# Cosine products of the filter on ScalarE, two batches' convolution taps after the first additions, and an odd copy ahead of a rounding

## The chip, the cores and the metric

The kernel runs on one core of one Trainium2 chip. The metric is the device time of one execution in microseconds; the time before is the median of three runs. The engines are TensorE (PE in the profile), VectorE (DVE), ScalarE (ACT), GpSimd (POOL) and SyncE (SP, which issues loads and stores). Each works through its own list of instructions in order, and they wait for each other through semaphores.

## What is computed

One transformer block on `x` of 4 batches, 512 tokens and 128 channels, with shifts and scales made from a conditioning vector. Cut to what matters here:

```python
h = layernorm(x) * (1 + ca) + sa
res = conv3(h @ w_in.T + b_in)            # 3 groups of 128 channels: x0, x1, v; taps along the tokens
filt = hyena_filter(...)                  # 2 filters (ORDER), 128 channels, 512 long
for n in range(2):
    y = irfft(rfft(v, 1024) * rfft(filt[n], 1024))[..., :512]
    v = y * x_n
x = x + ga * (v.T @ w_out.T + b_out)
h = layernorm(x) * (1 + cb) + sb
x = x + gb * moe(h)                       # 32 experts in 16 pairs, 6 chosen per token, one shared
```

## The kernel before

The long convolutions are done as matrix products with tables of cosines and sines. A forward transform has two halves in frequency (`kt` 0 and 1, `NK` = 2), and each half comes as a sum over even tokens and a sum over odd tokens, in two PSUM banks of 128x512. ScalarE copies the odd bank to the tile `odd` (`copy_odd`, L513), and VectorE's `fold` writes their difference and their sum (L764, L765) to the two banks. Products of fp32 are made in three matmuls of rounded parts (L971 to L973): `hi` is a rounded copy that ScalarE writes, `lo` the rest, which VectorE or GpSimd subtracts.

The filter is transformed first (`filter_forward`, banks 7, 6 and 3, 2). `rotate(kt)` turns its folded spectrum by an angle per frequency: for each of two sides, `filt_c` and `filt_s` are multiples by the cosine (L776, L777) plus multiples by the sine (L778, L779), on 128x256 each.

Then come four steps (`STEPS`): order `s // 2`, and two of the four batches (`step_batches(s)`: batches 0, 1 in steps 0 and 2, batches 2, 3 in steps 1 and 3). One step goes like this:

- TensorE turns `v` to tokens (`to_tokens`, L1056, in banks 0 and 1), ScalarE rounds them (`split_tokens`, L518, `tok_hi`), VectorE subtracts (L785, `tok_lo`).
- TensorE transforms (`step_forward`, banks 5, 4 and 3, 2), ScalarE copies the odd part, VectorE folds, multiplies by the filter (`multiply_spectra`, L797, L798), and adds (`add_products`, L805, L806).
- GpSimd makes sums and differences of the two sides (L425, L426), ScalarE rounds them (`split_spectra`, L535, `y_hi`), GpSimd subtracts (L430, `y_lo`).
- TensorE transforms back (`back`, banks 6 and 7), and VectorE's `gate` (L812) multiplies by the gate `x_n` and writes the next `v`. The gates of step `s - 1` stand on VectorE between the second folding and the second multiplication of step `s`.

The convolution's taps: TensorE projects group and batch number `m` to a bank (`project`, L1021; `conv_bank(m)`: 2 to 5 for `v`'s four batches, 6 and 7 or 0 and 1 for the gates), ScalarE writes the middle tap with its bias (L495), and VectorE adds the outer taps (`outer_taps(m)`, L754, L756), which raises `v_done` for `m` below 4 and `gates_done` above.

The order on every engine is written out by hand. VectorE before the steps:

```python
            for m in range(B):
                outer_taps(m)
            for b in range(HB):
                split_tokens(0, b)
            for kt in range(NK):
                if kt:
                    dve.wait_ge(filt_done, 2 * kt)
                fold(kt, FILTER_EVEN[kt])
                rotate(kt)
            dve.wait_ge(filt_done, 2 * NK)
            dve.wait_ge(ga_done, B)
```

`ga_done` is raised by GpSimd for each batch, after `x[:, b] = x[:, b] + ga * b_out` (L398). That is the end of a row of operations on `ga` (L387 to L398) that starts once `h_lo_done` is raised (VectorE, L747). The tile `y` of the steps lies over `ga`.

## Time and profile before

| | us |
|---|---|
| median of three runs | 307.75 (307.15 to 308.2) |
| profiled execution, time | 309.02 |
| profiled execution, span from first to last instruction | 307.2 |
| TensorE busy | 254.7 (83%) |
| VectorE busy | 235.6 (77%) |
| GpSimd busy | 167.6 (55%) |
| ScalarE busy | 149.8 (49%) |

The mean granted TensorE clock is 0.95 of full speed. The span lacks what lies around the first and last instruction, 1.8 us here. In what follows a row of a timeline is: start, duration, engine, line, operation, what it writes and reads, the shape and how many were merged; in brackets the idle time of the engine before it and what ended it. Durations of neighbours on one engine overlap by about 0.1 us, so a step's cost is read from start to start. The stretch from 36 to 112 us holds the filter's second half and the four steps; residual, routing and experts follow.

### The profile page before, as it was taken

How to read it: one execution, taken by the hardware profiler on the slowest of the kernel's cores; microseconds unless marked ns; L12 is line 12 of the kernel's file. 1: busy time of each engine (PE TensorE's matmuls, PEld its weight loads, DVE VectorE, ACT ScalarE, POOL GpSimd, SP SyncE). 2: the span in 40 equal slices, each digit the busy share in tenths (PEclk: the TensorE clock that was granted, in tenths of full speed). 3: DMA queues.
4: the chain of work that ended last, by engine and by line, in shares of the span. 5: the costliest groups of instructions: out<-in, count | busy, mean ns of one | idle time of the engine just before them, and what ended most of it. 6: DMA issues, size and time to landing. Idle time of an engine off the chain costs nothing.

```text
span 307.2 us, 4360 instructions
## 1 busy us (share of the span) xinstructions
PE 254.7 (83%) x1258; PEld 205.5 (67%) x1258; DVE 235.6 (77%) x543; ACT 149.8 (49%) x272; POOL 167.6 (55%) x136
## 2 busy tenths in 40 slices
PE   2778938698998762957979899989899999999993
PEld 0643937486987761945757668858588888888871
DVE  1896996999898969685999856999956676567660
ACT  1435631655435222752474785453556545555551
POOL 0300995766777785250644565455566565665662
PEclk9999986979999967788799999999999999999999
DMA  6793003000010103004631237246239544336501
GB/s 176 230 418 124 2 0 102 0 3 0 2 53 0 53 0 102 0 9 103 165 109 61 85 72 163 71 126 146 78 85 162 151 138 125 98 127 145 137 9 34
DMA packets 17994, 28.17 MB, mean 92 GB/s; under 512 B 3155, under 2 KB 7828, under 8 KB 17462
## 3 DMA queue, kind: packets, MB, share of 16 engines
q1 hardware_dynamic: 17398, 23.73, 29.7%
q0 software_dynamic: 576, 4.19, 3.6%
q8 instruction: 9, 0.15, 0.2%
q14 instruction: 11, 0.09, 0.1%
HBM read 26.61 MB, written 1.31 MB: 91 GB/s over the span
## 4 chain that ended last, share of the span: by engine, by line
POOL 30%; DVE 27%; issue 22%; PE 11%; ACT 4%; DMA 3%; POOLq 1%; SPq 0%; DVEq 0%; ACTq 0%
POOL act_lo L449 21%; PE bank L971 2%; DVE y L797 2%; DVE bank L798 2%; PE bank L973 2%; PE bank L972 2%; DVE act L930 2%; POOL even_odd L425 2%; DVE masked L848 2%; POOL x L398 2%; POOL even_odd L426 1%; DVE y L806 1%; PE bank L1012 1%; DMA pos_t<-in_pos_t 1%; DVE bank L765 1%
## 5 line engine op out<-in xcount | busy, mean ns | idle before, releaser
L449 POOL TENSOR_TENSOR act_lo<-act,act_hi 128x512 fp32r<-128x512 f32 x68 | 87.9, 1294 | 74.8 <-ACT act_hi L620 74.4
L930 DVE TENSOR_TENSOR act<-bank,pair_weights 128x512 f32<-128x512 f32 x64 | 44.1, 688 | 29.8 <-PE bank L973 23.1
L971 PE MATMUL bank<-tok_hi,w_lo 128*128 128x512 f32 (+1 forms) x136 | 55.9, 411 | 4.1 <-DVE act L934 4.1
L634 ACT ACTIVATE bank<-bank 128x512 f32<-128x512 f32 x64 | 37.2, 581 | 37.5 <-PE bank L973 37.3
L620 ACT ACTIVATE act_hi<-act 128x512 fp32r<-128x512 f32 x68 | 42.5, 625 | 26.3 <-DVE act L934 25.9
L973 PE MATMUL bank<-tok_hi,w_hi 128*128 128x512 f32 (+1 forms) x136 | 54.2, 399 | 0.0
L972 PE MATMUL bank<-tok_lo,w_hi 128*128 128x512 f32 (+1 forms) x136 | 54.0, 397 | 0.0
L934 DVE TENSOR_TENSOR act<-bank,act 128x512 f32<-128x512 f32 x64 | 44.3, 691 | 6.9 <-ACT bank L634 2.6
L971 PEld LDWEIGHTS bank<-tok_hi,w_lo 128*128 128x128 f32 x136 | 26.1, 192 | 11.7 <-DVE act L934 6.2
L971 PE MATMUL bank<-act_hi,w_lo 128*128 128x512 f32 x68 | 28.6, 420 | 3.6 <-POOL act_lo L449 3.3
L973 PEld LDWEIGHTS bank<-tok_hi,w_hi 128*128 128x128 f32 x136 | 25.9, 190 | 6.1
L972 PEld LDWEIGHTS bank<-tok_lo,w_hi 128*128 128x128 f32 x136 | 26.1, 192 | 5.4
L971 PE MATMUL bank<-tok_hi,fwd_lo 128*128 128x256 f32 x64 | 20.1, 315 | 11.5 <-DVE filt_s L779 6.5
L973 PE MATMUL bank<-act_hi,w_hi 128*128 128x512 f32 x68 | 27.1, 398 | 0.0
L972 PE MATMUL bank<-act_lo,w_hi 128*128 128x512 f32 x68 | 26.9, 395 | 0.0
L971 PEld LDWEIGHTS bank<-tok_hi,fwd_lo 128*128 128x128 f32 x64 | 13.5, 212 | 14.5 <-DVE filt_s L779 6.7
L535 ACT ACTIVATE y_hi<-even_odd 128x512 fp32r<-128x512 f32 x16 | 10.1, 632 | 25.4 <-POOL even_odd L425 20.8
L425 POOL TENSOR_TENSOR even_odd<-y 128x512 f32<-128x512 f32 x8 | 10.3, 1293 | 21.1 <-DVE y L806 21.0
L971 PEld LDWEIGHTS bank<-act_hi,w_lo 128*128 128x128 f32 x68 | 12.9, 189 | 11.1 <-POOL act_lo L449 8.7
L430 POOL TENSOR_TENSOR y_lo<-even_odd,y_hi 128x512 fp32r<-128x512 f32 x16 | 20.2, 1290 | 0.0
L971 PE MATMUL bank<-inv_hi,y_lo 128*128 128x256 f32 x64 | 19.9, 311 | 0.0
L972 PE MATMUL bank<-tok_lo,fwd_hi 128*128 128x256 f32 x64 | 19.3, 302 | 0.0
(151 smaller groups left out, 537.6 us busy)
## 6 DMA issues: line engine op xcount, KB each, us to landing
pair_weights<-comb_rows SPq DMA_DIRECT2D x128, 128.0 KB, 3.1
w_stage<-in_w_experts SPq DMA_DIRECT2D x8, 384.0 KB, 3.2
x<-in_x SPq DMA_DIRECT2D x4, 256.0 KB, 5.8
fwd_hi<-in_fwd_hi POOLq DMA_DIRECT2D x1, 1024.0 KB, 5.3
fwd_lo<-in_fwd_lo POOLq DMA_DIRECT2D x1, 1024.0 KB, 7.1
inv_hi<-in_inv_hi POOLq DMA_DIRECT2D x1, 1024.0 KB, 9.8
inv_lo<-in_inv_lo POOLq DMA_DIRECT2D x1, 1024.0 KB, 12.3
out<-x SPq DMA_DIRECT2D x4, 256.0 KB, 2.4
```

Source lines behind the costliest of these rows:

```text
L398: gp.tensor_tensor(x[:, b], x[:, b], ga[:, b].unsqueeze(1).to_broadcast([P, NJ, D]), ALU.add).then_inc(ga_done, 1)
L425: gp.tensor_tensor(even_odd[:, 0], y[:, kt, 0], y[:, kt, 1], ALU.add).then_inc(even_odd_done, 1)
L430: gp.tensor_tensor(y_lo[:, slot(s, kt), par], even_odd[:, par], y_hi[:, slot(s, kt), par].bitcast(F32), ALU.subtract).then_inc(y_lo_done, 1)
L449: gp.tensor_tensor(act_lo[:, half_slot(u)], act[:, u % USLOTS], act_hi[:, half_slot(u)].bitcast(F32), ALU.subtract).then_inc(act_lo_done, 1)
L535: sc.activation(y_hi[:, slot(s, kt), par], even_odd[:, par], ACT.Copy).then_inc(y_hi_done, 1)
L620: sc.activation(act_hi[:, half_slot(u)], act[:, u % USLOTS], ACT.Copy).then_inc(act_hi_done, 1)
L634: sc.activation(gate[:] if u < PAIRS else silu_shared[:], gate[:], ACT.Silu).then_inc(silu_done, 1)
L930: ve.tensor_tensor(act[:, u % USLOTS], bank[UP_BANKS[u % USLOTS]][:], pair_weights[:, u % WSLOTS], ALU.mult).then_inc(gated_done, 1)
L934: ve.tensor_tensor(act[:, u % USLOTS], bank[GATE_BANKS[u % USLOTS]][:], act[:, u % USLOTS], ALU.mult).then_inc(act_done, 1)
L971: te.matmul(dst, sl, mh, start=start, stop=False)
L972: te.matmul(dst, sh, ml, start=False, stop=False)
L973: return te.matmul(dst, sh, mh, start=False, stop=stop)
```

## The change

It has three parts.

1. The cosine products of `rotate` go to ScalarE (`by_cosine`), eight activations of 128x256 with a scale per partition, behind the second odd copy and ahead of the first weight splits. VectorE waits for each side's pair (`cos_done`) and adds the sine products.
2. VectorE does the outer taps of batches 0 and 1 only ahead of the filter; those of batches 2 and 3 come after the first additions of step 0. The token splits of batches 2 and 3 on VectorE move from between step 0's first multiplication and addition to between its second ones. Step 0's transforms go to the filter's banks (7, 6 and 3, 2) and wait for `filt_done` 2 and 4. Before, they used 5, 4 and 3, 2 and waited for `v_done` 4 and for `filt_done` 4. Now all four `v_done` are waited for in step 1.
3. On ScalarE the first odd copy of steps 2 and 3 comes ahead of the rounding of the last spectrum of the step before, as it already does in step 1.

```diff
@@ -103,7 +103,7 @@
 
         GATE_BANKS, UP_BANKS = (0, 1, 4), (2, 3, 5)
         FILTER_ODD, FILTER_EVEN = (7, 3), (6, 2)
-        STEP_ODD, STEP_EVEN = (5, 3), (4, 2)
+        STEP_ODD, STEP_EVEN = ((7, 3),) + 3 * ((5, 3),), ((6, 2),) + 3 * ((4, 2),)
         banks = ctx.enter_context(nc.psum_tensor("bank", [P, 8, 512], F32))
         bank = [banks[:, i] for i in range(8)]
 
@@ -231,6 +231,7 @@
                              "prod_done"))
         y_done, even_odd_done, y_hi_done, y_lo_done, inv_mm = (
             sem(n) for n in ("y_done", "even_odd_done", "y_hi_done", "y_lo_done", "inv_mm"))
+        cos_done = sem("cos_done")
         logits_copied, tables_done = sem("logits_copied"), sem("tables_done")
         attn_mm, x1_done, h2_done, h2_hi_done, h2_lo_done, logits_mm, scores_done, comb_done, comb_tr, comb_t_done = (
             sem(n) for n in ("attn_mm", "x1_done", "h2_done", "h2_hi_done", "h2_lo_done", "logits_mm", "scores_done",
@@ -278,6 +279,11 @@
         def step_batches(s):
 
             return range(HB * (s % 2), HB * (s % 2) + HB)
+
+        def filter_parts(folded, side):
+
+            return [folded[:, side, i * HW:(i + 1) * HW].rearrange("p (n d) -> p n d", n=ORDER)
+                    for i in ((0, 1), (1, 0))[side]]
 
         def slot(s, kt):
 
@@ -522,6 +528,19 @@
             for b in range(HB):
                 split_tokens(0, b)
             copy_odd(1, bank[FILTER_ODD[1]])
+            def by_cosine(kt):
+
+                act_e.wait_ge(folded_done, 2 * kt + 2)
+                folded = banks[:, FILTER_EVEN[kt]:FILTER_EVEN[kt] + 2]
+                for side in range(2):
+                    hc, hs = filter_parts(folded, side)
+                    i = 2 * kt + side
+                    cos = consts[:, 4 + i:5 + i]
+                    sc.activation(filt_c[:, :, i], hc, ACT.Copy, scale=cos).then_inc(cos_done, 1)
+                    sc.activation(filt_s[:, :, i], hs, ACT.Copy, scale=cos).then_inc(cos_done, 1)
+
+            for kt in range(NK):
+                by_cosine(kt)
             for q in range(EARLY_CHUNKS):
                 split_weights(q)
 
@@ -540,16 +559,13 @@
                         split_tokens(s, b)
                     for m in step_projections(s):
                         project(m)
-                if s == 1:
-                    copy_odd(NK + NK * s, bank[STEP_ODD[0]])
+                copy_odd(NK + NK * s, bank[STEP_ODD[s][0]])
                 if s:
                     split_spectra(NK * s - 1)
-                if s != 1:
-                    copy_odd(NK + NK * s, bank[STEP_ODD[0]])
                 if s == 0:
                     for b in step_batches(1):
                         split_tokens(1, b)
-                copy_odd(NK + NK * s + 1, bank[STEP_ODD[1]])
+                copy_odd(NK + NK * s + 1, bank[STEP_ODD[s][1]])
                 if s < 2:
                     for m in step_projections(s):
                         project(m)
@@ -768,13 +784,11 @@
             def rotate(kt):
 
                 folded = banks[:, FILTER_EVEN[kt]:FILTER_EVEN[kt] + 2]
-                two = lambda a: a.rearrange("p (n d) -> p n d", n=ORDER)
                 for side in range(2):
-                    hc, hs = (two(folded[:, side, i * HW:(i + 1) * HW]) for i in ((0, 1), (1, 0))[side])
+                    hc, hs = filter_parts(folded, side)
                     i = 2 * kt + side
-                    cos, sin, neg = (consts[:, 4 * a + i:4 * a + i + 1] for a in (1, 2, 3))
-                    ve.tensor_scalar(filt_c[:, :, i], hc, cos, None, ALU.mult)
-                    link(ve.tensor_scalar(filt_s[:, :, i], hs, cos, None, ALU.mult))
+                    sin, neg = (consts[:, 4 * a + i:4 * a + i + 1] for a in (2, 3))
+                    dve.wait_ge(cos_done, 2 * i + 2)
                     ve.scalar_tensor_tensor(filt_c[:, :, i], hs, sin, filt_c[:, :, i], ALU.mult, ALU.add)
                     ve.scalar_tensor_tensor(filt_s[:, :, i], hc, neg, filt_s[:, :, i], ALU.mult,
                                             ALU.add).then_inc(filt_done, 1)
@@ -788,7 +802,7 @@
             def multiply_spectra(s, kt):
 
                 n, q = s // 2, NK * s + kt
-                folded = banks[:, STEP_EVEN[kt]:STEP_EVEN[kt] + 2]
+                folded = banks[:, STEP_EVEN[s][kt]:STEP_EVEN[s][kt] + 2]
                 shape = [P, 2, 2 * HB, D]
                 tiles = lambda a: a.rearrange("p i (r d) -> p i r d", d=D)
                 f = lambda a: a[:, n, 2 * kt:2 * kt + 2].unsqueeze(2).to_broadcast(shape)
@@ -801,7 +815,7 @@
 
                 dve.wait_ge(prod_done, NK * s + kt + 1)
                 quarter = lambda a: a.rearrange("p side (i c) -> p (side i) c", i=2)
-                dst, src = quarter(y[:, kt]), quarter(banks[:, STEP_EVEN[kt]:STEP_EVEN[kt] + 2])
+                dst, src = quarter(y[:, kt]), quarter(banks[:, STEP_EVEN[s][kt]:STEP_EVEN[s][kt] + 2])
                 ve.tensor_tensor(dst[:, 0:4:3], dst[:, 0:4:3], src[:, 1:3], ALU.subtract)
                 ve.tensor_tensor(dst[:, 1:3], dst[:, 1:3], src[:, 0:4:3], ALU.add).then_inc(y_done, 1)
 
@@ -865,7 +879,7 @@
                                         weight_sum[:, at].unsqueeze(2).to_broadcast([P, NJ, E]), ALU.mult,
                                         ALU.mult).then_inc(comb_done, 1)
 
-            for m in range(B):
+            for m in range(HB):
                 outer_taps(m)
             for b in range(HB):
                 split_tokens(0, b)
@@ -880,16 +894,19 @@
                 for kt in range(NK):
                     if NK * s + kt:
                         dve.wait_ge(y_done, NK * s + kt)
-                    fold(NK + NK * s + kt, STEP_EVEN[kt])
+                    fold(NK + NK * s + kt, STEP_EVEN[s][kt])
 
                     if s and kt == NK - 1:
                         for b in step_batches(s - 1):
                             gate(s - 1, b)
                     multiply_spectra(s, kt)
-                    if s + kt == 0 or (1 <= s < STEPS - 1 and kt == NK - 1):
+                    if s < STEPS - 1 and kt == NK - 1:
                         for b in step_batches(s + 1):
                             split_tokens(s + 1, b)
                     add_products(s, kt)
+                    if s + kt == 0:
+                        for m in range(HB, B):
+                            outer_taps(m)
                     if (s, kt) in ((0, 1), (1, 0)):
                         for m in step_projections(s):
                             outer_taps(m)
@@ -1064,11 +1081,11 @@
                 for kt in range(NK):
                     if s:
                         pe.wait_ge(y_done, NK * (s - 1) + kt + 1)
-                    elif kt:
-                        pe.wait_ge(filt_done, 2 * NK)
+                    if s == 1:
+                        pe.wait_ge(v_done, B)
                     else:
-                        pe.wait_ge(v_done, B)
-                    forward(bank[STEP_EVEN[kt]], bank[STEP_ODD[kt]], kt, lambda t: (tok_hi[:, t, b:b + HB], tok_lo[:, t, b:b + HB]))
+                        pe.wait_ge(filt_done, 2 * kt + 2)
+                    forward(bank[STEP_EVEN[s][kt]], bank[STEP_ODD[s][kt]], kt, lambda t: (tok_hi[:, t, b:b + HB], tok_lo[:, t, b:b + HB]))
 
             def back(s, b):
```

## Rows read from the trace of the kernel before

**Rows 1.** The chain of waits from 36 to 112 us: start, duration, what.
```profile
41.64 4.94 POOL x L398 x4
...
81.90 0.59 ACT odd L513
```

**Rows 2.** GpSimd's timeline: the first operation on `ga`, and a weight split.
```profile
30.96 1.94 POOL L387 TENSOR_SCALAR ga_sign<-ga 128x512 f32<-128x512 f32 x1 [17.35 <-DVE h_lo L747]
...
116.22 3.56 POOL L407 TENSOR_TENSOR w_lo<-w_stage,w_hi 128x768 fp32r<-128x768 f32 x2
```

**Rows 3.** VectorE's timeline: filter, steps, and the statistics after them.
```profile
37.69 0.69 DVE L764 TENSOR_TENSOR bank<-bank,odd 128x512 f32<-128x512 f32 x1
...
42.53 0.70 DVE L764 TENSOR_TENSOR bank<-bank,odd 128x512 f32<-128x512 f32 x1
...
47.38 0.70 DVE L764 TENSOR_TENSOR bank<-bank,odd 128x512 f32<-128x512 f32 x1
...
48.71 1.22 DVE L797 TENSOR_TENSOR y<-bank,filt_c 128x1024 f32<-128x1024 f32 x1
...
53.29 1.29 DVE L785 TENSOR_TENSOR tok_lo<-bank,tok_hi 128x512 fp32r<-128x512 f32 x2 [2.21 <-ACT tok_hi L518]
...
60.73 0.74 DVE L754 SCALAR_TENSOR_TENSOR gates<-bank,cols,gates 128x511 f32<-128x511 f32 x1
...
63.62 0.69 DVE L764 TENSOR_TENSOR bank<-bank,odd 128x512 f32<-128x512 f32 x1
...
72.75 1.29 DVE L812 TENSOR_TENSOR v<-bank,gates 128x512 f32<-128x512 f32 x2
...
73.95 1.21 DVE L797 TENSOR_TENSOR y<-bank,filt_c 128x1024 f32<-128x1024 f32 x1
...
76.22 1.27 DVE L785 TENSOR_TENSOR tok_lo<-bank,tok_hi 128x512 fp32r<-128x512 f32 x2
...
82.61 0.70 DVE L764 TENSOR_TENSOR bank<-bank,odd 128x512 f32<-128x512 f32 x1 [1.03 <-ACT odd L513]
...
114.37 0.81 DVE L678 TENSOR_SCALAR var_eps<-mv 128x4 f32<-128x4 f32 x1
...
115.73 0.16 DVE L686 SCALAR_TENSOR_TENSOR newton<-newton,var_eps 128x4 f32<-128x4 f32 x1
...
116.32 1.71 DVE L686 SCALAR_TENSOR_TENSOR newton<-newton,var_eps 128x4 f32<-128x4 f32 x1
```

**Rows 4.** ScalarE's timeline: token roundings and the filter's second odd copy.
```profile
34.49 1.11 ACT L518 ACTIVATE tok_hi<-bank 128x512 fp32r<-128x512 f32 x2
...
39.07 0.60 ACT L513 ACTIVATE odd<-bank 128x512 f32<-128x512 f32 x1 [3.46 <-DVE bank L765]
...
74.28 1.19 ACT L518 ACTIVATE tok_hi<-bank 128x512 fp32r<-128x512 f32 x2 [1.62 <-PE bank L1056]
```

**Rows 5.** ScalarE by line and shape: xcount, busy us, mean ns, idle before.
```profile
L478 ACT ACTIVATE decay<-rows,consts 128x256 f32<-128x256 f32 x4 | 1.7, 496 | 0.0
```

**Rows 6.** TensorE's timeline: transforms, projections, way back and transposes.
```profile
47.40 0.58 PE L971 MATMUL bank<-tok_hi,fwd_lo 128*128 128x256 f32 x1 [6.48 <-DVE filt_s L779]
...
65.33 1.88 PE L1021 MATMUL bank<-h_t,w_in_t 128*128 128x512 f32 x4
...
66.64 0.68 PE L971 MATMUL bank<-inv_hi,y_lo 128*128 128x256 f32 x1
...
77.55 0.39 PE L971 MATMUL bank<-tok_hi,fwd_lo 128*128 128x256 f32 x1 [0.99 <-DVE tok_lo L785]
...
89.74 1.34 PE L1056 MATMUL bank<-ident,v 128*128 128x128 f32 x8 [0.53 <-DVE v L812]
```

**Rows 7.** By microsecond: busy of PE, PEld, DVE, ACT, POOL; granted clock, DMA, GB/s.
```profile
44.00:45.00 1.00, 0.00 (x0) 0.00 (x0) 0.96 (x3) 0.52 (x1) 1.00 (x2) 0.63 0.00 0
...
61.00:62.00 1.00, 1.00 (x7) 1.00 (x8) 0.96 (x2) 0.00 (x0) 0.99 (x1) 0.66 0.06 16
...
64.00:65.00 1.00, 1.00 (x8) 1.00 (x7) 0.97 (x3) 0.22 (x1) 1.00 (x2) 0.63 0.00 0
```

## The prediction

> **What bounds the kernel now.** I read the chain of waits first, for the stretch of filter and convolution steps (36 to 112 us), because all the edited code runs there. Two things stand in it. GpSimd's four additions `x += ga` are on the chain up to 41.64 + 4.94 = 46.58 us, and from there on the chain is mostly VectorE, with ScalarE's copy of the odd half in it at 81.90 us [rows 1]. GpSimd's own timeline says where those additions come from: a serial row of operations that begins at 30.96 us, when VectorE's `h_lo` is done, and which the diff does not touch [rows 2].
>
> VectorE's timeline comes next. The reader is to see starts: the filter's two foldings at 37.69 and 42.53, the first folding of step 0 at 47.38 (0.8 us after GpSimd's 46.58, so that wait costs nothing now), a wait of 2.21 us before 53.29 for ScalarE's `tok_hi`, step 1's first folding at 63.62, and a wait of 1.03 us before 82.61 for the odd copy [rows 3]. Step 3 repeats step 2's pattern, with the same wait. So VectorE bounds this part, with three short waits. The timelines of ScalarE [rows 4] and TensorE [rows 6] say what follows what, and the table by microsecond gives the granted clock [rows 7].
>
> The line of this change is therefore: when does VectorE begin step 0, how long until step 1's first folding (47.38 to 63.62, 16.24 us now), and what do the two later copies give back.
>
> **Filter: two batches' taps and the cosine products leave VectorE.** Two batches of taps are 63.62 - 60.73 = 2.89 us [rows 3]. They stood ahead of the token splits. But a split cannot start before ScalarE's `tok_hi`, whose pair ends at 34.49 + 1.11 = 35.60 [rows 4]. So the second split ends near 36.3, and the first folding starts at 36.35 in place of 37.69: 1.34 us earlier, not 2.89.
>
> Each rotation is now eight instructions in 42.53 - 37.69 = 4.84 us less the folding's 48.71 - 47.38 = 1.33, so 0.44 each [rows 3]. Four of them go to ScalarE. No row has ScalarE multiplying 128x256 out of PSUM. The nearest has the same shape and one per-partition scale: 0.50 us [rows 5]. From below it is an odd copy of twice the size (0.60) less half of it, 0.3; from above, that 0.60 itself [rows 4]. I take 0.50, and 0.40 from start to start, since a pair of 0.60 copies takes 1.11. Working: the second odd copy starts 1.38 after the folding starts (37.69 to 39.07), at 37.73; it holds the queue for 0.51; the four products end at 38.74, 39.14, 39.54 and 39.94; VectorE's last two sine additions run from 40.0 to 40.87. The second folding is at 40.9, its products end at 42.28 + 3 x 0.40 + 0.50 = 43.98, and the filter is done at 44.9 (now 47.38).
>
> **But step 0 does not begin there.** The unchanged line after the rotations waits for all four of GpSimd's additions, since `y` lies over `ga`. They end at 46.58 [rows 1], and nothing ahead of them moves [rows 2]. Step 0's first folding starts at 46.63: **-0.75 us**, and 1.7 us of what was saved is spent waiting. This wait also covers the unknown ScalarE price: at 0.3 or 0.6 a product the filter ends between 43.5 and 45.6, still ahead of 46.58. Step 0's transforms in banks 7, 6 and 3, 2 wait for the rotations; the first then runs from 40.9, the second from about 44.9, both beside the same wait. One takes a quarter of 11.66 us, 2.9 [rows 6]; if the first ran wholly at 1.2 GHz, at most 5.8, and its output would be there at 46.7, just when it is wanted. Behind ScalarE's eight products stand two weight splits and the next odd copy; they too are done before 46.6.
>
> The Trainium skill, page "ScalarE: Activation LUTs", section "Rules for kernel authors", speaks against this edit: multiplications belong on VectorE, which can be up to about three times faster. The row says 0.50 against VectorE's 0.44 in fp32. By the rule taken at its limit a product would cost 1.5 us and the filter would be late; that is a rival below, by the row it is nothing.
>
> **Step 0 and the moved taps.** From 46.63: folding 1.33, multiplications 2.37 (48.71 to the begin of the idle time, 53.29 - 2.21 = 51.08), additions 1.20 (as two 128x512 operations, 72.75 to 73.95), so 51.53. Now come the two batches' taps, **+2.89**, to 54.42. The old wait for `tok_hi`, **-2.21**, is gone. What is late next: ScalarE's order in step 0 is odd copy, the two token splits of batches 2 and 3, then the second odd copy. Those splits need transposes, which need these very taps. Before, the taps were long over. So the second odd copy, ready in itself since about 48, is queued behind them: last tap 54.50, `tok_hi` 0.84 later (a gate that ends at 72.75 + 0.69 = 73.44 is followed by `tok_hi` at 74.28 [rows 3, 4]), 55.34; odd copy 0.51 later and 0.60 long, 56.45; folding 0.12 after it (81.90 + 0.59 to 82.61 [rows 1, 3]), 56.57. That is a **new wait of 2.15 us** on VectorE. Then folding 1.33, multiplications 2.27 (73.95 to 76.22), splits 1.20, additions 1.20, taps 2.89: step 1's first folding at 65.46 against 63.62, **+1.84**. (-0.75 + 2.89 - 2.21 + 2.15 = +2.08; the rest, -0.24, is steps that butt without a semaphore between them.)
>
> **Step 1's transforms are later too.** They need the token splits, which moved from 53.29 to 60.17. TensorE can start at 60.17 + (77.55 - 76.22) = 61.50 (now its first half ran long before 63.62). Transforms of a step and the way back take 11.66 us (77.55 to 89.74 - 0.53), two projections 66.64 - 65.33 = 1.31 [rows 6]: 74.47 at 2.4 GHz. VectorE wants the second batch's result at 65.46 + (72.75 - 63.62) + 0.60 = 75.19, so at full clock TensorE is hidden. But it stands nearly idle from about 56.5 to 61.5. In this trace the granted clock fell to 0.50 near 44.3, with TensorE idle from 47.40 - 6.48 = 40.92, and TensorE worked at 0.50 from 61.3 to 64.7 [rows 6, 7]; 0.50 is 1.2 GHz, 1.00 is 2.4. 3.4 us at the lower level costs 1.7: 76.17, gate at 76.2 in place of 73.35, **+2.85**. Bounds: none of it low (+1.84), or twice as long, 6.8 us (3.4 lost, +4.5).
>
> **Odd copy ahead of the rounding, steps 2 and 3.** The copy's source is ready near 79.2 (half of the transforms from 77.55), so VectorE's 1.03 us before 82.61 goes. But the same step's gate needs the way back, which ends at 89.21, while the second gate starts now at 89.74 - 0.06 - 0.69 + 0.60 = 89.6 [rows 6]. It can come only 0.3 earlier; then TensorE is late. Two steps: **-0.6**, bounds 0 and -2.06. The roundings behind the copy wait for GpSimd's sums, which follow the last additions at 77.4 + 1.2 and take 1.3 (to about 80), when the copy, 0.60 from 79.2, is over: they lose nothing.
>
> **Sum.** +2.85 - 0.6 = +2.25. After the steps, residual, routing and experts hang serially on the last additions and move with them. The profiled execution took 309.02 us (span 307.2 and 1.8 around it), 1.27 above the median; 309.02 + 2.25 = 311.3 in its terms, and on the median 307.75 + 2.25 = **310.0**.
>
> **Rivals.** What this kernel's measurement can tell from no change is about 0.3%, 306.8 to 308.7.
> *The clock stays at 2.4 GHz* in step 1's transforms: VectorE bounds, +1.84 - 0.6 = +1.24, 309.0. For it: few transposes and projections run at 53 to 56; against it: the pause of 5 us is longer than the 3.4 from 40.92 to 44.3 [rows 6, 7]. 0.16.
> *The clock stays low twice as long*: +4.5 - 0.6 = +3.9, 311.6. 0.10.
> *The odd copies pay in full*, if the way back is not the bound: +2.85 - 2.06 = +0.8, 308.5. The 0.53 pause in front of 89.74 speaks against it. 0.07.
> *GpSimd's additions end with the filter* at 44.9 because VectorE reads less: the tokens and with them TensorE come 1.7 earlier, +0.55, 308.3. Nothing ahead of them is shorter; 0.03.
> *Faster: the statistics miss GpSimd's weight split.* `newton` costs 1.71 at 116.32 while GpSimd splits weights from 116.22, and 0.16 at 115.73; two such, and 0.81 at 114.37 [rows 2, 3]: 1.55 x 2 + 0.65 = 3.75 us. If they came apart, 2.25 - 3.75 = -1.5, 306.25. It decides if VectorE gains over 1.3 us on GpSimd there; both hang on the same additions, so 0.04.
> *ScalarE's product costs three times as much* (the page's rule): products end at 38.24 + 3 x 1.39 + 1.49 = 43.9, then 51.9, filter at 52.8, 6.2 later than 46.63: +8.4, 316. 0.02.
> The change doing nothing is no case: order and banks differ by construction. The forecast has 0.58.
>
> **Numbers.** 308.2 to 311.7: from the GpSimd case to the long low clock, leaving out under 2 in 10. Faster 0.07 (the collision, and a little for what I did not see), same 0.13, slower 0.80.
>
> **What would show it.** Right: VectorE idle about 1.7 us until GpSimd's `x`, and about 2 us before step 0's second folding until the odd copy, which starts directly behind `tok_hi`; clock 0.50 near 62; no idle before the later foldings but a short one between the two gates. Wrong: no wait for `x`, or the second folding ahead of 55.8, or step 1's gates near 73.

## The result and the profile after

The changed kernel is slower: 311.39 us (median of six runs, 309.37 to 312.25) against 307.34 (six runs, 307.15 to 308.2). The medians differ by 4.05 us; the ratio over all executions is recorded as 1.010, with a 95% interval from 1.0051 to 1.0149. Run once more beside its parts, on another chip, it was 311.22 against 309.07, ratio 1.0074 (1.0046 to 1.0103). So the change costs 2 to 4 us; the forecast was +2.25 and 310.0.

The profiled execution took 312.25 us, with a span of 310.5. Since everything in an execution moves with its start, I read the traces from one mark: the begin of GpSimd's first operation on `ga`, 30.96 us before [rows 2] and 31.28 here. GpSimd's timeline after:

```profile
31.28 1.94 POOL L393 TENSOR_SCALAR ga_sign<-ga 128x512 f32<-128x512 f32 x1 [17.04 <-DVE h_lo L763]
...
41.89 5.04 POOL L404 TENSOR_TENSOR x<-x,ga 128x512 f32<-128x512 f32 x4
```

The last addition ends at 41.89 + 5.04 = 46.93. VectorE's timeline shows what came of it:

```profile
36.67 0.69 DVE L780 TENSOR_TENSOR bank<-bank,odd 128x512 f32<-128x512 f32 x1
...
47.01 0.70 DVE L780 TENSOR_TENSOR bank<-bank,odd 128x512 f32<-128x512 f32 x1 [1.90 <-POOL x L404]
...
51.95 0.74 DVE L770 SCALAR_TENSOR_TENSOR v<-bank,cols,v 128x511 f32<-128x511 f32 x1
...
57.36 0.70 DVE L780 TENSOR_TENSOR bank<-bank,odd 128x512 f32<-128x512 f32 x1 [2.44 <-ACT odd L519]
...
60.96 1.28 DVE L799 TENSOR_TENSOR tok_lo<-bank,tok_hi 128x512 fp32r<-128x512 f32 x2
...
67.88 0.70 DVE L780 TENSOR_TENSOR bank<-bank,odd 128x512 f32<-128x512 f32 x1 [1.56 <-PE bank L990]
...
78.34 0.69 DVE L826 TENSOR_TENSOR v<-bank,gates 128x512 f32<-128x512 f32 x1 [0.40 <-PE bank L990]
...
86.49 0.69 DVE L780 TENSOR_TENSOR bank<-bank,odd 128x512 f32<-128x512 f32 x1
...
94.27 0.69 DVE L826 TENSOR_TENSOR v<-bank,gates 128x512 f32<-128x512 f32 x1 [0.71 <-PE bank L990]
```

The first folding of the filter is at 36.67 (37.69 before [rows 3]). Step 0 begins at 47.01 and waits 1.90 us for GpSimd's `x`, so the taps and cosine products that left VectorE ahead of it bought little: it begins 15.73 us after the mark, against 16.42 in the kernel before. The two batches' taps then run from 51.95, and a new wait of 2.44 us for the odd copy stands before 57.36. Step 1's first folding starts at 67.88 (63.62 before), now after a wait of 1.56 us for TensorE, which the prediction did not have. The second gate of step 1 waits too (78.34). In step 2 the wait of 1.03 us before the first folding is gone (86.49), and 0.71 us of waiting for TensorE stand at the second gate instead (94.27).

ScalarE's timeline gives the reason for the 2.44 us:

```profile
38.54 0.47 ACT L539 ACTIVATE filt_c<-bank,consts 128x256 f32<-128x256 f32 x1
...
45.42 0.61 ACT L519 ACTIVATE odd<-bank 128x512 f32<-128x512 f32 x1
...
54.70 0.60 ACT L524 ACTIVATE tok_hi<-bank 128x512 fp32r<-128x512 f32 x1 [8.67 <-PE bank L1073]
...
56.14 0.60 ACT L524 ACTIVATE tok_hi<-bank 128x512 fp32r<-128x512 f32 x1 [0.84 <-PE bank L1073]
...
56.63 0.59 ACT L519 ACTIVATE odd<-bank 128x512 f32<-128x512 f32 x1
...
84.26 0.60 ACT L519 ACTIVATE odd<-bank 128x512 f32<-128x512 f32 x1 [1.11 <-PE bank L990]
```

The odd copy at 56.63 starts right behind the second `tok_hi`, as the prediction had it. ScalarE was idle for 8.67 us ahead of the first one, in front of a copy whose transform TensorE had ended near 48.5. TensorE's timeline and the table by microsecond show the clock's part:

```profile
53.53 1.13 PE L1073 MATMUL bank<-ident,v 128*128 128x128 f32 x4 [5.01 <-DVE v L772]
...
62.29 0.58 PE L988 MATMUL bank<-tok_hi,fwd_lo 128*128 128x256 f32 x1 [3.51 <-DVE tok_lo L799]
```

```profile
58.00:59.00 1.00, 0.79 (x2) 0.00 (x0) 0.97 (x3) 1.00 (x4) 0.00 (x0) 1.00 0.00 0
...
61.00:62.00 1.00, 0.00 (x0) 0.00 (x0) 1.00 (x3) 1.00 (x2) 1.00 (x1) 0.67 0.00 0
...
63.00:64.00 1.00, 1.00 (x7) 1.00 (x7) 1.00 (x2) 0.00 (x0) 0.86 (x2) 0.50 0.00 0
...
68.00:69.00 1.00, 1.00 (x9) 1.00 (x9) 1.00 (x2) 0.00 (x0) 1.00 (x1) 0.92 0.08 16
```

Four transposes take 1.13 us here; before, eight took 1.34 [rows 6]. Step 1's transforms begin at 62.29, and the granted clock fell between 61 and 62, in the pause before them (3.51 us idle), and rose shortly after 68: 5.9 us of this work ran at 1.2 GHz (0.50).

### The profile page after: what moved, and what is told of

It is laid out like the page before. It is cut to its first block, busy times and chain, and to the rows that moved or that the text cites. A ratio compares the mean times of both kernels' runs of the same rounds, so it can differ in the third digit from the quotient of the medians.

```text
span 310.5 us, 4365 instructions
## 1 busy us (share of the span) xinstructions
PE 254.9 (82%) x1258; PEld 205.0 (66%) x1258; DVE 232.3 (75%) x535; ACT 153.0 (49%) x280; POOL 167.7 (54%) x136
## 3 DMA queue, kind: packets, MB, share of 16 engines
q1 hardware_dynamic: 17398, 23.73, 29.1%
## 4 chain that ended last, share of the span: by engine, by line
DVE 26%; POOL 26%; PE 22%; issue 20%; ACT 3%; DMA 2%; POOLq 1%; SPq 0%; DVEq 0%; ACTq 0%
POOL act_lo L455 21%; PE bank L988 6%; PE bank L989 5%; PE bank L990 5%; DVE act L947 2%; DVE y L811 2%; DVE act L951 2%; DVE bank L812 2%; PE bank L1038 2%; DVE masked L862 2%; POOL x L404 2%; DMA pos_t<-in_pos_t 2%; PE bank L1029 1%; DVE rstd L703 1%; DVE stats L686 1%
## 5 line engine op out<-in xcount | busy, mean ns | idle before, releaser
L990 PE MATMUL bank<-tok_hi,fwd_hi 128*128 128x256 f32 x64 | 19.6, 306 | 0.0
```

The costliest lines, as they stand in the source:

```text
L990: return te.matmul(dst, sh, mh, start=False, stop=stop)
```

## The experiments

Twelve runs follow, in three groups (e0 to e3; e4 to e7; e6_again to e11), each group on one chip and beside its own runs of the kernel before. e6_again repeats e6, so they are eleven kernels. The whole in one table first. The first four columns are from each profile, in us from the mark: step 0's first and second folding, step 1's first folding, the end of the last addition of step 3. "Rest" is from there to the end of the span. Median and ratio are of all executions.

| kernel | step 0, 1st | step 0, 2nd | step 1, 1st | last addition | rest | median us | ratio to before (interval) |
|---|---|---|---|---|---|---|---|
| before | 16.42 | 24.84 | 32.66 | 79.14 | 197.1 | 307.34 | |
| changed | 15.73 | 26.08 | 36.60 | 83.17 | 196.1 | 311.39 | 1.010 (1.0051 to 1.0149) |
| e0_after | 15.72 | 26.05 | 36.49 | 82.84 | 196.6 | 311.22 | 1.0074 (1.0046 to 1.0103) |
| e1_cosine_odd | 16.21 | 24.09 | 31.91 | 77.74 | 198.5 | 307.02 | 0.9934 (0.9899 to 0.9968) |
| e2_taps_only | 15.68 | 26.02 | 35.58 | 82.68 | 198.8 | 312.84 | 1.0138 (1.0095 to 1.0181) |
| e3_odd_only | 16.41 | 24.70 | 32.52 | 78.38 | 196.5 | 307.52 | 0.9966 (0.9937 to 0.9995) |
| e4_odd_first0 | 15.72 | 23.54 | 32.41 | 78.28 | 196.4 | 307.30 | 0.9952 (0.9924 to 0.9979) |
| e5_filler | 15.75 | 25.71 | 34.59 | 80.43 | 198.5 | 309.63 | 1.0008 (0.9977 to 1.0038) |
| e6_taps_in_wait | 16.63 | 22.73 | 30.55 | 76.85 | 198.9 | 306.43 | 0.9924 (0.9891 to 0.9956) |
| e7_ga_apart | 14.87 | 25.21 | 34.87 | 81.21 | 199.0 | 311.69 | 1.0075 (1.0045 to 1.0104) |
| e6_again | 16.63 | 22.73 | 30.54 | 76.81 | 196.8 | 305.61 | 0.9919 (0.9881 to 0.9958) |
| e9_taps_in_filter | 15.76 | 21.87 | 29.69 | 75.34 | 197.1 | 304.14 | 0.9869 (0.9825 to 0.9913) |
| e10_filter_ga | 15.51 | 22.17 | 29.99 | 75.97 | 195.7 | 302.62 | 0.9814 (0.9772 to 0.9856) |
| e11_tail_filler | 15.72 | 22.15 | 29.97 | 75.99 | 195.4 | 302.59 | 0.9813 (0.9776 to 0.9850) |

The kernel before had medians of 309.07, 309.39 and 307.89 us in the three groups, so only ratios are compared between groups. The changed kernel ran in the first group alone; where e4 to e7 are set against it, its ratio comes from another chip. Below, a number of microseconds "by the ratio" is the ratio's distance from 1 times the group's median of the kernel before. The mark itself lies between 29.1 and 31.3 us, and the rest varies over 3.6 us. The edited stretch (from the mark to the last addition) is steadier: 82.84 and 83.17 for the same kernel, 76.85 and 76.81 for another, and 75.34 and 75.99 for e9 and e11, whose code is the same up to there. Differences of stretches below about 0.7 us are therefore not safe, and the kernel before has one profile only.

### The three parts one at a time

**e0_after**: the changed kernel unaltered.

> The changed kernel once more, unaltered, beside the parts below on one chip. Theory (step 0 begins at GpSimd's last addition, the moved taps push ScalarE's second odd copy of step 0 back, and step 1's transforms come late and partly at 1.2 GHz): 309.4 to 312.3 us as in its six runs, about 4 us above the kernel before, and the spread comes from how long the lower clock lasts. Rival (the 4 us are luck of those executions): under 309.

It measured 311.22 (309.41 to 311.8), +0.74%, in the expected span, but 2.2 us above its own group's kernel before, where about 4 was expected: that kernel was slower here too. The loss is not luck; its size depends on the group.

**e1_cosine_odd**: parts 1 and 3 of the change without part 2.

```diff
-        STEP_ODD, STEP_EVEN = ((7, 3),) + 3 * ((5, 3),), ((6, 2),) + 3 * ((4, 2),)
+        STEP_ODD, STEP_EVEN = 4 * ((5, 3),), 4 * ((4, 2),)
...
-            for m in range(HB):
+            for m in range(B):
                 outer_taps(m)
...
-                    if s < STEPS - 1 and kt == NK - 1:
+                    if s + kt == 0 or (1 <= s < STEPS - 1 and kt == NK - 1):
...
-                    if s + kt == 0:
-                        for m in range(HB, B):
-                            outer_taps(m)
...
-                    if s == 1:
-                        pe.wait_ge(v_done, B)
-                    else:
-                        pe.wait_ge(filt_done, 2 * kt + 2)
+                    elif kt:
+                        pe.wait_ge(filt_done, 2 * NK)
+                    else:
+                        pe.wait_ge(v_done, B)
```

> Cosine products on ScalarE and the odd copies ahead, but all four batches' taps, the banks and the token splits where they were before. Theory: the filter ends near 46.3 instead of 47.4, step 0 begins at 46.6 with GpSimd's last addition, the second transform and the tokens behind it come 1.0 earlier, steps 2 and 3 give 0.3 each: about -1.6 us against the kernel before, 305.7. Rival (the products are dear on ScalarE): slower than before.

Faster than before: ratio 0.9934, about -2.0 us, and -1.40 in the stretch. Without part 2, the other two parts gain. One detail was missed: step 0 starts at 16.21 from the mark, not with GpSimd's last addition, because ScalarE's odd copy stands behind the cosine products and the two weight splits. VectorE's timeline:

```profile
46.61 0.70 DVE L780 TENSOR_TENSOR bank<-bank,odd 128x512 f32<-128x512 f32 x1 [1.05 <-ACT odd L519]
```

**e2_taps_only**: part 2 alone.

```diff
-            for kt in range(NK):
-                by_cosine(kt)
...
-                copy_odd(NK + NK * s, bank[STEP_ODD[s][0]])
+                if s == 1:
+                    copy_odd(NK + NK * s, bank[STEP_ODD[s][0]])
                 if s:
                     split_spectra(NK * s - 1)
+                if s != 1:
+                    copy_odd(NK + NK * s, bank[STEP_ODD[s][0]])
...
-                    dve.wait_ge(cos_done, 2 * i + 2)
...
+                    ve.tensor_scalar(filt_c[:, :, i], hc, cos, None, ALU.mult)
+                    link(ve.tensor_scalar(filt_s[:, :, i], hs, cos, None, ALU.mult))
```

> Only the moved taps, the moved token splits and the filter's banks in step 0; the cosine products stay on VectorE and the odd copies where they were. Theory: the filter then ends at 46.0 to 46.4, still ahead of GpSimd's 46.6 to 46.9, so nothing is lost by the missing cosine part; without the two odd copies it is 0.6 above the changed kernel: about +4.6 against the kernel before, 311.9. Rival (the cosine part or the odd copies cause the loss): close to the kernel before.

312.84 us, 1.0138, which is +4.3 us by the ratio and +3.54 in the stretch: part 2 carries the whole loss. Its stretch is not 0.6 longer than e0's, as the missing odd copies would have it, but 0.16 shorter; step 1's first folding comes 0.91 earlier (35.58 against 36.49), where TensorE had to work at 1.2 GHz for 3.4 us and not for 5.2. And the filter, with all eight products on VectorE, is still ahead of GpSimd; its timeline has the wait for `x` at 0.64 us instead of 1.90, and the same 2.44 us for the odd copy:

```profile
44.79 0.70 DVE L781 TENSOR_TENSOR bank<-bank,odd 128x512 f32<-128x512 f32 x1 [0.64 <-POOL x L404]
...
55.13 0.70 DVE L781 TENSOR_TENSOR bank<-bank,odd 128x512 f32<-128x512 f32 x1 [2.44 <-ACT odd L519]
```

**e3_odd_only**: part 3 alone. The edit is written here against the kernel before; the kernel that ran has the banks listed per step, with the values that they had before.

```diff
-                if s == 1:
-                    copy_odd(NK + NK * s, bank[STEP_ODD[0]])
+                copy_odd(NK + NK * s, bank[STEP_ODD[0]])
                 if s:
                     split_spectra(NK * s - 1)
-                if s != 1:
-                    copy_odd(NK + NK * s, bank[STEP_ODD[0]])
```

> Only the odd copies of steps 2 and 3 ahead of the rounding. Theory (the way back ends just ahead of the second gate): 0.3 us a step, -0.6, 306.7. Rival (VectorE's two waits of 1.03 us fall away whole): -2.06, 305.3.

0.9966, about -1.05 us; -0.76 in the stretch. The rival of -2.06 us lies just outside the interval (-0.15 to -1.95), and the stretch speaks against it too. Its timeline has both halves of the reason, no wait ahead of step 2's first folding and a new one at the gate:

```profile
80.47 0.69 DVE L778 TENSOR_TENSOR bank<-bank,odd 128x512 f32<-128x512 f32 x1
...
88.25 0.69 DVE L825 TENSOR_TENSOR v<-bank,gates 128x512 f32<-128x512 f32 x1 [0.71 <-PE bank L986]
```

### The wait for the odd copy, and the clock

**e4_odd_first0**: one exchange on ScalarE in step 0.

```diff
+                copy_odd(NK + NK * s + 1, bank[STEP_ODD[s][1]])
                 if s == 0:
                     for b in step_batches(1):
                         split_tokens(1, b)
-                copy_odd(NK + NK * s + 1, bank[STEP_ODD[s][1]])
```

> The changed kernel with one exchange on ScalarE: in step 0 the second odd copy stands ahead of the token roundings of batches 2 and 3. Theory: VectorE's wait ahead of step 0's second folding (2.44 us in the changed kernel's profile) goes and the token splits come as much earlier: -2.4 against the changed kernel, about 309. Rival (the lower clock alone costs the 4 us): -0.5 or less, 311.

It gained more than expected: 0.9952 where the changed kernel has 1.0074, about -3.8 us, and now it is faster than the kernel before. VectorE's timeline has neither of the two waits:

```profile
53.01 0.69 DVE L780 TENSOR_TENSOR bank<-bank,odd 128x512 f32<-128x512 f32 x1
...
61.88 0.69 DVE L780 TENSOR_TENSOR bank<-bank,odd 128x512 f32<-128x512 f32 x1
```

The second folding comes 2.51 us earlier from the mark (23.54 against e0's 26.05), as expected. But step 1's first folding comes 4.08 earlier (32.41 against 36.49), since the wait for TensorE went as well. The tokens are ready sooner, so TensorE's pause ahead of step 1's transforms shrinks. TensorE's timeline, of e4 and then of e0:

```profile
57.93 0.39 PE L988 MATMUL bank<-tok_hi,fwd_lo 128*128 128x256 f32 x1 [1.37 <-DVE tok_lo L799]
```

```profile
60.71 0.58 PE L988 MATMUL bank<-tok_hi,fwd_lo 128*128 128x256 f32 x1 [3.85 <-DVE tok_lo L799]
```

In both the clock was at 0.50 during the transposes and back at 1.00 from 56 on. In e4 it stays there. In e0 it fell again inside the longer pause, before the transforms began at 60.71, and they ran at 0.50 until 65.9. The tables by microsecond, of e4 and of e0:

```profile
54.00:55.00 1.00, 1.00 (x4) 0.48 (x3) 0.97 (x2) 0.60 (x1) 0.00 (x0) 0.50 0.00 0
...
55.00:56.00 1.00, 1.00 (x4) 0.45 (x2) 1.00 (x2) 0.25 (x2) 0.00 (x0) 0.85 0.00 0
...
56.00:57.00 1.00, 0.56 (x2) 0.00 (x0) 1.00 (x2) 1.00 (x4) 0.00 (x0) 1.00 0.00 0
```

```profile
59.00:60.00 1.00, 0.00 (x0) 0.00 (x0) 1.00 (x3) 1.00 (x2) 0.89 (x1) 0.53 0.00 0
```

So the wait for the odd copy cost 2.5 us by itself and brought on another 1.6 us (4.08 - 2.51) of waiting for slow transforms.

**e5_filler**: matmuls of no use in two pauses of TensorE (nothing reads their results).

```diff
+            def filler(dst, n):
+                for i in range(n):
+                    te.matmul(dst[:, 0:HW], fwd_hi[:, 0, 0, 0, 0:P], tok_hi[:, 0, 0:HB], start=True, stop=True)
...
             step_forward(0)
+            filler(bank[0], 36)
             to_tokens(1)
             for m in step_projections(0):
                 project(m)
+            filler(bank[4], 24)
```

> The changed kernel with matmuls of no use in TensorE's pauses: 36 into bank 0 after step 0's transforms, 24 into bank 4 after the two projections. Everything that is needed stays as it is. Theory: the clock then stays at 2.4 GHz, the transposes take half, step 1's transforms are over before VectorE wants them, and VectorE bounds: second gate of step 1 at 75.6 instead of 78.3, -2.7 against the changed kernel, about 308.7, with less spread. Rival (the tokens are late, the clock doesn't matter): no gain, or slower where the filler itself stands in the way.

The last addition ends at 80.43 from the mark, 2.41 before e0's, where 2.7 was expected, and the ratio falls from 1.0074 to 1.0008. The median of 309.63 is 0.9 above the expected one, and the spread did not shrink: 307.75 to 311.56, which is 3.8 us, against e0's 2.4. The wait for the odd copy stays, a little shorter by the faster transposes (2.06 for 2.44), and the wait for TensorE ahead of step 1's first folding is gone:

```profile
56.62 0.70 DVE L780 TENSOR_TENSOR bank<-bank,odd 128x512 f32<-128x512 f32 x1 [2.06 <-ACT odd L519]
...
65.50 0.69 DVE L780 TENSOR_TENSOR bank<-bank,odd 128x512 f32<-128x512 f32 x1
```

The granted clock is 1.00 in the microseconds in question:

```profile
52.00:53.00 1.00, 0.34 (x3) 0.13 (x2) 0.96 (x2) 0.00 (x0) 1.00 (x2) 1.00 0.71 283
...
60.00:61.00 1.00, 0.00 (x0) 0.00 (x0) 1.00 (x3) 0.57 (x1) 1.00 (x2) 1.00 0.00 0
...
64.00:65.00 1.00, 1.00 (x11) 1.00 (x10) 0.96 (x3) 0.63 (x1) 1.00 (x2) 1.00 0.00 0
```

The clock alone was worth 2.4 us of the stretch. No run has this edit and e4's together; since both remove the same slow transforms, their gains (2.41 and 4.56) can't be expected to add.

**e7_ga_apart**: the wait for GpSimd taken away, by giving `ga` and `ga_sign` memory of their own.

```diff
-            [("silu_rep", [P, B, P], F32), ("ga", [P, B, D], F32),
-             ("ga_sign", [P, B, D], F32), ("turns", [HID, L], F32), ("angle", [HID, L], F32)],
+            [("silu_rep", [P, B, P], F32), ("turns", [HID, L], F32), ("angle", [HID, L], F32)],
...
+        ga, ga_sign = sb("ga", [P, B, D]), sb("ga_sign", [P, B, D])
...
-            dve.wait_ge(ga_done, B)
```

> The changed kernel with the tiles ga and ga_sign in memory of their own, and so without VectorE's wait for GpSimd's additions. Theory: step 0 begins when its first transform is over, 45.6 instead of 47.0: -1.4 against the changed kernel, about 310. Rival (that wait costs nothing, or what is gained there is lost again by waiting for the odd copy): 0.

Half a miss. In the profile step 0 starts at 14.87 instead of 15.72 from the mark, only 0.85 earlier, since the odd copy behind the weight splits is next. The last addition ends 1.63 before e0's, but only 0.85 of that is the earlier start: step 1's transforms ran at 1.2 GHz for 3.4 us in this profile and for 5.2 in e0's, and half of the 1.8 us between them is 0.9, about the rest. But the median did not move (1.0075 against 1.0074). Its rest was 199.0 us, 2.4 more than e0's. A gain of 0.85 us would be 0.3%, less than the intervals can tell, so whether the median gained anything stays open.

```profile
45.36 0.70 DVE L779 TENSOR_TENSOR bank<-bank,odd 128x512 f32<-128x512 f32 x1 [1.05 <-ACT odd L518]
...
55.70 0.70 DVE L779 TENSOR_TENSOR bank<-bank,odd 128x512 f32<-128x512 f32 x1 [2.44 <-ACT odd L518]
...
65.36 0.70 DVE L779 TENSOR_TENSOR bank<-bank,odd 128x512 f32<-128x512 f32 x1 [0.69 <-PE bank L988]
```

### Better places for the taps

**e6_taps_in_wait** and **e6_again**: the taps of batches 2 and 3 fill VectorE's wait for GpSimd.

```diff
+            for m in range(HB, B):
+                outer_taps(m)
             dve.wait_ge(filt_done, 2 * NK)
             dve.wait_ge(ga_done, B)
...
-                    if s < STEPS - 1 and kt == NK - 1:
+                    if s + kt == 0 or (1 <= s < STEPS - 1 and kt == NK - 1):
...
-                    if s + kt == 0:
-                        for m in range(HB, B):
-                            outer_taps(m)
...
                 elif m == B:
-                    pe.wait_ge(filt_done, 2)
+                    pe.wait_ge(y_done, 1)
```

> The changed kernel, but the taps of batches 2 and 3 run right after the rotations, inside VectorE's wait for GpSimd, and the token splits of step 0 are back between the first multiplication and addition; the first gate projection waits for the first additions. Theory: VectorE is done with the taps at 48.0, step 0 begins 1.0 later than in the changed kernel, but the 2.9 us of taps, the wait for the odd copy and the late tokens are gone: step 1's first folding at 61.9 against 63.6 of the kernel before, with the odd copies' 0.6 about -2.5 against before, 304.8. Rival (the place of the taps is indifferent, VectorE's work sets the time): about the changed kernel's time.

> The kernel with batches 2 and 3's taps in the wait for GpSimd, repeated beside its successors: 2.4 us under the kernel before, as in its first run.

0.9924 and 0.9919, about -2.4 us against before. Step 0 starts 0.9 later than in the changed kernel, and step 1 six microseconds earlier, with no wait ahead of any of the foldings:

```profile
46.43 0.69 DVE L780 TENSOR_TENSOR bank<-bank,odd 128x512 f32<-128x512 f32 x1
...
60.35 0.69 DVE L780 TENSOR_TENSOR bank<-bank,odd 128x512 f32<-128x512 f32 x1
```

**e9_taps_in_filter**: the taps in two waits of the filter instead. The edit is written against e6.

```diff
-            for m in range(HB):
+            for m in range(HB + 1):
                 outer_taps(m)
...
                 fold(kt, FILTER_EVEN[kt])
+                if kt == 0:
+                    outer_taps(HB + 1)
                 rotate(kt)
...
-            for m in range(HB, B):
-                outer_taps(m)
             dve.wait_ge(filt_done, 2 * NK)
```

> As the one with the taps in the wait for GpSimd, but batch 2's taps stand ahead of the first token splits (VectorE waits 1.46 us there for the rounding) and batch 3's behind the filter's first folding (where it waits 1.52 us for the cosine products). Theory: both waits hold the 1.45 us of a batch's taps, the filter is done as early as before, and step 0 begins with GpSimd's last addition, 15.7 us after GpSimd's first operation on ga instead of 16.6: -0.9. Rival (one of the two waits is too short and the filter moves): 0.

Step 0 starts at 15.76, 0.87 earlier than e6_again, the last addition ends 1.47 earlier, and the ratio is 0.9869. What exceeds the expected 0.9 is this execution's luck: e11, with the same code up to the last addition, ends it at 75.99, 0.82 before e6_again's. Of the 0.65 us between the two, 0.28 is there at step 0's second folding; step 0's first transform ran at 1.2 GHz for 2.9 us in e9's profile and for 5.9 in e11's. Where the other 0.37 comes from stays open. VectorE waits for GpSimd again, now with all taps done:

```profile
45.88 0.70 DVE L780 TENSOR_TENSOR bank<-bank,odd 128x512 f32<-128x512 f32 x1 [1.97 <-POOL x L404]
...
59.81 0.69 DVE L780 TENSOR_TENSOR bank<-bank,odd 128x512 f32<-128x512 f32 x1
```

**e10_filter_ga**: the same with `ga` and `ga_sign` apart (the edit of e7).

> The same with ga and ga_sign in memory of their own and without VectorE's wait for GpSimd. Theory: step 0 begins at 14.9 us after GpSimd's first operation on ga, when the odd copy behind the two weight splits is over, instead of 15.7: -0.8 against the kernel with the taps in the filter's waits. Rival (as in the changed kernel, where this edit moved the last addition 1.6 earlier but not the median): 0 in the median, and the last addition earlier all the same.

The ratio is 0.9814, but not by the expected way. Step 0 starts at 15.51, not 14.9, after 1.73 us of waiting for its first transform, which ran while the clock was at 1.2 GHz; the last addition ends at 75.97, 0.6 later than e9's but level with e11's, so no effect of this edit on the stretch is shown. The profile's rest is 1.4 us shorter than e9's (195.7 against 197.1). Why the median is lower by 1.5 us stays open.

```profile
45.11 0.70 DVE L779 TENSOR_TENSOR bank<-bank,odd 128x512 f32<-128x512 f32 x1 [1.73 <-PE bank L987]
```

**e11_tail_filler**: e9 with useless matmuls in two later pauses of TensorE.

```diff
+            filler(bank[0], 36)
             for b in range(HB):
                 attention_out(b)
...
                     if par == 0 and (s, b) == (STEPS - 1, HB):
+                        for _ in range(48):
+                            te.matmul(bank[1][:, 0:HW], fwd_hi[:, 0, 0, 0, 0:P], tok_hi[:, 0, 0:HB], start=True, stop=True)
                         turn_norm(0, 1)
```

> The kernel with the taps in the filter's waits, and useless matmuls in TensorE's two pauses behind the steps (36 ahead of the output projection, 48 ahead of the second normalisation's transposes). Theory (the time from the last addition to the end, 196.7 to 199.7 us in the profiles so far, varies with how long the clock is at 1.2 GHz in the routing): the clock stays at 2.4 GHz there, the output projection takes half, -1 to -3 us and less spread. Rival (the spread comes from the loads in front of the experts): no change.

302.59 us, all six executions within 302.35 to 303.06 (e9: 303.23 to 306.06), ratio 0.9813. Four stretches of e9, and the same four of e11; the third number from the end is the clock:

```profile
104.00:112.00 8.00, 6.09 (x28) 5.92 (x28) 5.42 (x19) 1.99 (x3) 6.29 (x8) 0.57 0.00 0
...
112.00:120.00 8.00, 2.28 (x11) 2.28 (x12) 7.38 (x26) 2.74 (x6) 3.12 (x2) 0.67 0.34 98
...
120.00:128.00 8.00, 7.67 (x59) 7.39 (x58) 5.91 (x31) 5.85 (x12) 3.92 (x3) 0.90 0.00 0
...
128.00:136.00 8.00, 4.74 (x19) 4.01 (x20) 6.08 (x21) 3.17 (x4) 2.39 (x2) 0.79 0.05 10
```

```profile
104.00:112.00 8.00, 6.79 (x57) 6.41 (x56) 6.27 (x21) 2.00 (x3) 6.21 (x8) 1.00 0.00 0
...
112.00:120.00 8.00, 6.45 (x57) 6.25 (x55) 7.42 (x25) 3.33 (x7) 3.58 (x3) 1.00 0.33 100
...
120.00:128.00 8.00, 5.80 (x49) 5.53 (x48) 7.76 (x31) 5.98 (x11) 5.20 (x4) 0.96 0.00 0
...
128.00:136.00 8.00, 5.97 (x24) 5.15 (x25) 4.85 (x19) 2.88 (x4) 0.76 (x1) 0.62 0.11 34
```

The clock rises from 0.57, 0.67 and 0.90 to 1.00, 1.00 and 0.96, and in the fourth stretch, behind the filler, it is lower (0.62 against 0.79). The rest of the execution falls from 197.1 to 195.4. All six executions are below all six of e9, but the profile's rest alone would not show the gain: e10 has 195.7 without a filler, and the same median.

## Why the prediction was right, and where its sizes were off

*What bounds.* Right. Step 0 waits for GpSimd's `x` for 1.90 us (1.7 forecast) and starts 0.69 earlier from the mark (0.75 forecast). e2 shows the cover from the other side: without the cosine part, step 0 starts as early (15.68).

*The cosine products.* Right in size: they last 0.47 to 0.49 us, 0.36 from start to start, where 0.50 and 0.40 were taken. On VectorE the same products took 0.48 in the trace before, as this row of its timeline shows:

```profile
39.01 0.48 DVE L776 TENSOR_SCALAR filt_c<-bank,consts 128x256 f32<-128x256 f32 x1
```

So ScalarE was no dearer. The Trainium skill's rule ("ScalarE: Activation LUTs", "Rules for kernel authors") gives its factor of up to about 3 for bf16. The prediction left that condition out; these products are fp32, so the factor was no price for them.

*The new wait.* Right in place and cause, 2.44 for 2.15. The clock was left out of it: each batch's transposes take 1.13 us at 1.2 GHz, and e5, with the clock up, waits 0.38 less.

*Step 1's transforms late, in part at 1.2 GHz.* The mechanism was right, the term mis-sized. I took 3.4 us of low clock, costing 1.7; the changed kernel's trace has 5.9 us, costing 2.95, which is 1.25 more. The transforms also began 0.47 later than forecast (31.01 from the mark against 61.50 - 30.96 = 30.54). The gate of step 1 that was to come 2.85 later came at 78.34 - 31.28 = 47.06 from the mark against 73.35 - 30.96 = 42.39, 4.67 later, and the two differences are 1.72 of the 1.82 missing. That is near my rival with twice the duration (+4.5), to which I gave 0.10. How long the clock stays down differs from execution to execution: the same kernel has 5.9 us in one profile and 5.2 in the other (e0).

*A sign that failed.* I expected no idle time before the later foldings, and step 1's first one waits 1.56 us for TensorE. The prediction's own numbers held such a wait: TensorE begins at 61.50, a quarter of 11.66 is 2.9, and 1.7 more at the low clock makes 66.1, later than VectorE's 65.46. It adds nothing to the sum, because the later gate waits for TensorE in any case.

*The odd copies.* Right: 4.67 at the gate and 4.03 at the last addition leave 0.64 given back (0.6 forecast), and e3 alone has 0.76. The wait of 1.03 went, and 0.71 at the second gate took its place.

*The sum.* +4.03 and +3.70 in the two profiled stretches against +2.25 (the rest was 1.0 and 0.5 shorter than before); +2.3 by the ratio on the second chip (0.0074 of 309.07), +3.1 by that on the first. The range of 308.2 to 311.7 held the median, close to its upper end. That owes something to luck: 307.75 and the profiled +4.03 would be 311.8, just outside. What was not foreseen is that the two losses are coupled: e4 shows that without the odd copy's wait, step 1's transforms don't run at the low clock, so the change is one exchanged line away from a gain.

*The rivals.* Clock stays up: as a case e5 gives it, +1.29 in the stretch, for the +1.24 forecast. Clock low twice as long: close to what happened. GpSimd's additions end with the filter: refuted, they end 15.65 after the mark (46.93 - 31.28), before 15.62. The odd copies in full: refuted by e3. The cosine price: refuted by the 0.47 to 0.49 us of the products and by e1. The collision of VectorE's statistics with GpSimd's weight split did not come apart; in the profile after, both operations of 1.72 us are there again, 4.35 us later.

## What to carry to other kernels

When work is moved behind another piece, follow its product through the in-order queue of each engine that consumes it: here taps that came some 18 us later on VectorE cost VectorE itself little (2.89 us of taps where a wait of 2.21 had stood), but they held up an unrelated, ready copy on ScalarE. Look for a wait that already exists and is long enough to hold the moved work (1.46 and 1.52 us here, against 1.45 us for a batch's taps); that turned +0.74% into -1.3%. The wait of 1.90 us was too short for both batches' 2.89, and step 0 came 0.9 later (e6). When executions differ by 1%, compare stretches of the traces from a common mark as well as medians, and note how long TensorE worked at 1.2 GHz in each. Even a stretch is not exact: two profiles of the same code differed by 0.65 us (e9 and e11).

## What was not expected of the hardware

The time TensorE worked at 1.2 GHz after a pause varied: 3.4 us of work at 61.3 to 64.7 in the trace before, 5.9 us in the one after, 5.2 in e0's. Filling the pauses with 60 matmuls of 128x256 gave back 2.4 us of the stretch (e5), and with 84 behind the steps the spread of six executions was 0.7 us and not 2.8 (e11 against e9). The 60 matmuls did not reduce the spread of the executions (3.8 us). The kernel before, which had a span of 1 us in its first six executions, had one of 3.6 us in 29 executions on another chip.
